# A graph-attention layer on eight cores: masks and low halves of six chunks run in one piece behind their own chain

## The chip, the cores and the metric

The kernel runs on the 8 NeuronCores of one Trainium2 chip. Every core makes 1024 of the 8192 output rows and repeats the work on the 8192 nodes; the cores do not talk to each other. The metric is device time in microseconds (us) of the slowest core.

## The reference, cut to what matters

A layer norm with a ReLU, then a hyperbolic graph-attention layer over a dense 0/1 matrix `adj` (8192 x 8192), then a residual:

```python
h = jnp.maximum(_layernorm(x, axis=-1), 0.0)
logx = logmap0(h, c)                      # sqrtK * arccosh(x[:, :1]) * y / |y|
h_in = logmap0(proj(expmap0(concat(0, logx[:, 1:] @ W_gcn))))
h = h_in @ W_att
e = h @ a_att[:F_] + (h @ a_att[F_:]).T
att = softmax(jnp.where(adj > 0, e, MASK_FILL), axis=1)
emb = proj(elu(att @ h), c)
out = x + expmap0(sigmoid(logmap0(emb, c)), c)
```

In the softmax over a row the term `h @ a_att[:F_]` is the same for all columns and falls out. So each node j has one weight w_j, and a row of the output is a sum of w_j times the node's vector over the nodes that `adj` names.

## The kernel before, in words

The 8192 nodes are 64 tiles of 128. They are worked on in 9 chunks (`CHUNKS`): two of 4 tiles (chunks 0 and 1) and seven of 8 (chunks 2 to 8). Five engines run their own instruction lists in program order and meet through semaphores.

For each chunk c VectorE (DVE) computes the sums of the layer norm, `bn(t)` (L826), one for each tile, and joins them in `mean_sums` (L831); then one dot product for each tile, `product(t)` (L840); then `chain(c)`, some twenty small operations on 128x8 numbers (L885 to L938) that turn norms into the weights of the chunk's nodes. The chain waits for ScalarE (ACT) at four points: L885 for the two roots of the chunk (L490), L902 for a root (L498), L907 for a logarithm (L503), L922 for an exponential (L508, which itself waits for L914). Most small operations need the one just before them. L936 writes the weights `gr` and L938 their inverse.

When L936 is done, ACT writes the tile's "high half" `high(t)` (L476), a float16 copy of the scaled node vectors in `g`. DVE makes from the integer edges the masks, `mask(t)` (L849, in `ring`), and the "low half" `low(t)` (L1004): what float16 lost of the high half. So `low(t)` waits for `high(t)`. TensorE (PE) multiplies both halves of a tile with its mask (L714 and L715) once mask, low half and three more columns written by GpSimd (POOL) are there. Tiles go through PE in order, 768 of the core's 1024 rows first (`tile_a`); a second pass (`tile_b`, L722) does the other 256.

ACT's order in chunk c: the ReLUs of chunk c+1 (L465) between the four small functions of chain c, the last of which is L508; then six squares of chunk c+1 (L471), then the highs of chunk c with the last two squares between the first highs, and then the roots of chunk c+1 (L485, L490).

The object of the change is DVE's order. `chain(c, others)` takes, between its small operations, the next piece of work from the generator `others` (a "filler"): three in front of L885, and seventeen more at the calls of `next(others, None)`. `between(c)` yields the fillers. Before the change these are, in this order: mask and low of each tile of chunk c-1; `bn` of chunk c+2 (and its `mean_sums`); `product` of chunk c+1. What the chain has not used runs behind it. At some tiles a step of `bound_vector` goes along (L978, L981, and once L986 to L990): a small iteration that takes turns with PE (L697), on numbers that only the end needs.

POOL issues the loads of the edges (L386, and L391 for the second pass) and does some ten small operations behind each L938. SyncE (SP) loads the node vectors.

Of the kernel before, what the change touches and what calls it, by code (L numbers as in the profile page):

```python
# [39 lines left out]
CHUNKS = ((0, 4), (4, 8)) + tuple((a, a + 8) for a in range(8, TILES, 8))  # L40
# [54 lines left out]
def chunk_of(t):  # L95
    return next(c for c, (a, b) in enumerate(CHUNKS) if t < b)


def gnn_kernel(nc, x_nodes, x_rows, adj_a, adj_b, w_gcn, weights, out):
    with ExitStack() as ctx:  # L100
# [199 lines left out]
        def h_tile(t):  # L300
            return xs[:, t % XRING, :]
# [5 lines left out]
        def mask_tile(t):  # L307
            return ring[:, t % (RING * GA), :]


        BOUND_TILES = [4 + BOUND_EVERY * i for i in range(BOUND_STEPS + 1)]
        BOUND_END = BOUND_TILES[-1] + 2 * BOUND_EVERY
        BOUND_LAG = 6
# [499 lines left out]
        def _(dve):  # L813
# [9 lines left out]
            def bn(t):  # L823
                if t in [a for a, _ in CHUNKS]:
                    dve.wait_ge(x_loaded[chunk_of(t)], 16)
                stats.go(dve.bn_stats(st[:, t, :], h_tile(t)))  # L826

            def mean_sums(c):
                cs = slice(*CHUNKS[c])
                stats.settle()  # L830
                dve.scalar_tensor_tensor(out=nsum[:, cs], in0=st[:, cs, 1], scalar=-1.0, in1=st[:, cs, 4],  # L831
                                         op0=ALU.mult, op1=ALU.subtract).then_inc(sums_ready, 1)

            def product(t):

                dve.wait_ge(h_ready, t + 1)
                if t == 0:
                    dve.wait_ge(v_ready, 1)
                after(dve, hv_ready, t - 1)
                dve.scalar_tensor_tensor(out=junk_v[:, t % 2, 1:D], in0=h_tile(t)[:, 1:D], scalar=1.0,  # L840
                                         in1=v[:, 1:D], op0=ALU.mult, op1=ALU.mult,
                                         accum_out=hv[:, t:t + 1]).then_inc(hv_ready, 1)

            def mask(t):

                if t == CHUNKS[chunk_of(t)][0]:
                    dve.wait_ge(adj_loaded[chunk_of(t)], 16)
                edges = mask_tile(t)[:, 0:ROWS_A]
                dve.tensor_scalar(edges, edges, 0.0, beta[:, t:t + 1], ALU.is_gt, ALU.mult).then_inc(mask_ready, 1)  # L849
# [6 lines left out]
            def mask_b(t):  # L856
                if t % GB == 0:
                    dve.wait_ge(adjb_loaded[t // GB], 16)
                dve.tensor_scalar(adjb[:, t, :], adjb[:, t, :], 0.0, beta[:, t:t + 1], ALU.is_gt, ALU.mult)\  # L859
                   .then_inc(maskb_ready, 1)  # L860
# [111 lines left out]
            def bound_vector():  # L972


                for i in range(BOUND_STEPS):
                    dve.wait_ge(bound_ready, i + 1)
                    dve.wait_ge(bound_step, i + 1)
                    step.go(dve.tensor_scalar(sc[:, 6:8], bound_ps, 1.0, -1.0, ALU.min, ALU.add))  # L978
                    yield
                    step.settle()  # L980
                    dve.tensor_tensor(steps[:, i + 1, :], steps[:, i, :], sc[:, 6:8], ALU.add).then_inc(bound_step, 1)  # L981
                    yield
                dve.wait_ge(bound_ready, BOUND_STEPS + 1)

                dve.wait_ge(bound_step, BOUND_STEPS + 1)
                step(dve.tensor_scalar(sc[:, 6:8], bound_ps, -BOUND_LEVEL, 0.0, ALU.add, ALU.min))  # L986

                dve.scalar_tensor_tensor(out=sc[:, 9:11], in0=steps[:, BOUND_STEPS, :], scalar=sc[:, 1:2], in1=bound_ps,
                                         op0=ALU.mult, op1=ALU.mult, accum_out=sc[:, 4:5]).then_inc(bound_ends, 1)
                dve.scalar_tensor_tensor(out=sc[:, 6:8], in0=sc[:, 6:8], scalar=1.0, in1=sc[:, 6:8],  # L990
                                         op0=ALU.mult, op1=ALU.mult, accum_out=sc[:, 5:6]).then_inc(bound_ends, 1)

            def bound_norms():

                dve.wait_ge(bound_summed, 1)
                dve.wait_ge(bound_ends, 2)
                step.go(dve.tensor_scalar(sc[:, 6:7], bound_sums[:, 0:1], NORM_FLOOR2, None, ALU.max))

                step(dve.tensor_scalar(sc[:, 7:8], bound_sums[:, 1:2], -BOUND_LEVEL ** 2, 0.0, ALU.add, ALU.max))
                dve.sem_inc(bound_squares, 1)  # L1000

            def low(t):
                dve.wait_ge(high_ready, t + 1)
                dve.scalar_tensor_tensor(out=g[:, t, 1, :], in0=h_tile(t), scalar=gr[:, t:t + 1], in1=g[:, t, 0, :],  # L1004
                                         op0=ALU.mult, op1=ALU.subtract).then_inc(low_ready, 1)

            def between(c):


                if c:  # L1010
                    for t in range(*CHUNKS[c - 1]):
                        mask(t)
                        yield
                        low(t)
                        yield
                        if t - BOUND_LAG in BOUND_TILES or t - BOUND_LAG - 1 in BOUND_TILES:
                            next(bound, None)
                        if t - BOUND_LAG == BOUND_END:
                            bound_norms()
                if c + 2 < len(CHUNKS):  # L1020
                    for t in range(*CHUNKS[c + 2]):
                        bn(t)
                        yield
                    mean_sums(c + 2)
                if c + 1 < len(CHUNKS):
                    for t in range(*CHUNKS[c + 1]):
                        product(t)
                        yield
                for t in range(*MASKS_B.get(c, (0, 0))):
                    mask_b(t)  # L1030
                    yield

            def ends():

                step.go(dve.tensor_reduce(sc[:, 12:13], tv, AX.X, ALU.max, apply_absolute_value=True))
                step.go(dve.tensor_reduce(sc[:, 13:14], tv, AX.X, ALU.max))

                dve.wait_ge(bound_roots, 1)
                step.go(dve.reciprocal(sc[:, 6:7], sc[:, 6:7]))
                step(dve.tensor_scalar(sc[:, 7:8], sc[:, 7:8], BOUND_SLACK, 1.0 / SAFE_NORM, ALU.add, ALU.mult))  # L1040
                step.go(dve.tensor_tensor(sc[:, 7:8], sc[:, 7:8], sc[:, 6:7], ALU.mult))
                step.go(dve.scalar_tensor_tensor(out=tmp, in0=r_, scalar=-BOUND_LEVEL / SAFE_NORM, in1=hs,
                                                 op0=ALU.mult, op1=ALU.mult))
                step.settle()
                step.go(dve.tensor_scalar(c_, c_, sc[:, 7:8], 2.0, ALU.mult, ALU.add))
                step.settle()
                step(dve.scalar_tensor_tensor(out=tmp, in0=tmp, scalar=sc[:, 6:7], in1=c_, op0=ALU.mult, op1=ALU.add))
                step.go(dve.tensor_scalar(sc[:, 12:13], sc[:, 12:13], 1.0 / WIDE_T, None, ALU.mult))
                dve.tensor_reduce(sc[:, 14:15], tmp, AX.X, ALU.max).then_inc(ends_ready, 1)
# [10 lines left out]
            bound = bound_vector()  # L1060
            for c, (a, b) in enumerate(CHUNKS):
                others = between(c)
                chain(c, others)
                for _ in others:
                    pass
            ends()
            for t in range(*CHUNKS[-1]):
                mask(t)
# [235 lines left out]
```

## Time and profile before

| what | us |
|---|---|
| device time, median of 3 runs (lowest to highest) | 198.38 (197.82 to 198.86) |
| device time of the profiled execution | 198.46 |
| span of its slowest core, core 4 (all cores) | 196.9 (194.7 to 196.9) |
| DVE busy in the span | 150.4 |
| PE busy in the span | 144.5 |
| ACT busy in the span | 122.1 |

The device time holds 1.6 us more than the span of the slowest core. The times in the rows below count from the start of that core's span. A busy time says how long an engine had an instruction, not that it set the pace.

### The profile page before, as it was taken

How to read it: one execution, taken by the hardware profiler on the slowest of the kernel's cores; microseconds unless marked ns; L12 is line 12 of the kernel's file. 1: busy time of each engine (PE TensorE's matmuls, PEld its weight loads, DVE VectorE, ACT ScalarE, POOL GpSimd, SP SyncE). 2: the span in 40 equal slices, each digit the busy share in tenths (PEclk: the TensorE clock that was granted, in tenths of full speed). 3: DMA queues.
4: the chain of work that ended last, by engine and by line, in shares of the span. 5: the costliest groups of instructions: out<-in, count | busy, mean ns of one | idle time of the engine just before them, and what ended most of it. 6: DMA issues, size and time to landing. Idle time of an engine off the chain costs nothing.

```text
span 196.9 us, 4414 instructions; the slowest of 8 cores (194.7 to 196.9 us)
## 1 busy us (share of the span) xinstructions
PE 144.5 (73%) x883; PEld 96.9 (49%) x895; DVE 150.4 (76%) x708; ACT 122.1 (62%) x456; POOL 32.7 (17%) x103
## 2 busy tenths in 40 slices
PE   0049078397299999699997997999989999973000
PEld 0047034264156665456654554555778888862000
DVE  0389778998699999999999986899977890276141
ACT  3083699989889789598787984330113268914840
POOL 1260040404204113213434040120000000000000
PEclk9999958859969999889999999999999999998555
DMA  5899999999999999999999999999160000004001
GB/s 118 228 315 217 165 232 260 211 167 206 233 139 228 207 165 264 166 163 161 162 146 154 178 166 167 170 140 137 26 213 1 2 3 0 3 7 158 3 2 58
DMA packets 13216, 28.26 MB, mean 144 GB/s; under 512 B 512, under 2 KB 10752, under 8 KB 12288
## 3 DMA queue, kind: packets, MB, share of 16 engines
q0 software_dynamic: 9488, 16.78, 58.0%
q1 hardware_dynamic: 3408, 10.49, 16.3%
q10 hardware_dynamic: 288, 0.66, 1.5%
q8 instruction: 10, 0.16, 0.3%
q14 instruction: 22, 0.18, 0.3%
HBM read 43.65 MB, written 1.05 MB: 227 GB/s over the span
## 4 chain that ended last, share of the span: by engine, by line
DVE 36%; issue 27%; ACT 22%; DMA 5%; PE 4%; DVEq 2%; ACTq 1%
ACT g L476 9%; DMA adjb<-weights 5%; DVE adjb L859 5%; DVE g L1004 5%; ACT xs L465 3%; DVE ring L849 3%; ACT junk_a L471 3%; DVE st L826 2%; DVE xs L1107 2%; PE psum L752 1%; DVE xs L1160 1%; DVE junk_v L840 1%; ACT junk_v L609 1%; PE psum L722 1%; PE psum L674 1%
## 5 line engine op out<-in xcount | busy, mean ns | idle before, releaser
L714 PE MATMUL psum<-ring,g 128*128 128x512 bf16 x244 | 89.1, 405 | 14.2 <-DVE g L1004 7.7
L715 PE MATMUL psum<-ring,g 128*128 128x259 bf16 x256 | 74.1, 289 | 0.7
L714 PEld LDWEIGHTS psum<-ring,g 128*128 128x128 f16 x256 | 27.3, 107 | 49.0 <-issue 23.6
L465 ACT ACTIVATE xs<-xs,s 128x256 f32<-128x256 f32 x64 | 31.6, 495 | 6.2 <-DVE s L831 6.2
L476 ACT ACTIVATE g<-xs,s 128x256 f16<-128x256 f32 x64 | 27.8, 495 | 4.7 <-DVE s L936 4.7
L1004 DVE SCALAR_TENSOR_TENSOR g<-xs,s,g 128x256 f16<-128x256 f32 x64 | 30.4, 474 | 0.4 <-ACT g L476 0.4
L722 PE MATMUL psum<-adjb,g 128*128 128x256 bf16 x256 | 29.2, 273 | 0.0
L826 DVE BATCH_NORM_STATS2 st<-xs 128x6 f32<-128x256 f32 x64 | 23.6, 410 | 6.4 <-DMA xs<-x_nodes 6.4
L715 PEld LDWEIGHTS psum<-ring,g 128*128 128x128 f16 x256 | 26.1, 102 | 4.8
L849 DVE TENSOR_SCALAR ring<-ring,s 128x768 bf16<-128x768 bf16 x64 | 26.6, 416 | 0.6 <-issue 0.2
L722 PEld LDWEIGHTS psum<-adjb,g 128*128 128x128 f16 x256 | 25.0, 98 | 3.9
L471 ACT ACTIVATE junk_a<-xs 128x255 bf16<-128x255 f32 x64 | 25.6, 401 | 0.0
L840 DVE SCALAR_TENSOR_TENSOR junk_v<-xs,v 128x255 bf16<-128x255 f32 x64 | 23.8, 418 | 0.7 <-issue 0.4
L420 POOL CAST ring<-s 128x8 bf16<-128x8 f32 (+1 forms) x9 | 2.0, 222 | 68.2 <-DVE s L938 68.2
L577 ACT ACTIVATE xs<-xs,e 128x256 f32<-128x256 f32 x8 | 4.1, 509 | 14.4 <-DVE e L1100 14.4
L859 DVE TENSOR_SCALAR adjb<-adjb,s 128x256 bf16<-128x256 bf16 x64 | 12.8, 274 | 0.0
L697 PE MATMUL psum<-e,gram 128*128 128x1 f32 x64 | 8.7, 257 | 5.3 <-DVE e L981 5.3
L697 PEld LDWEIGHTS psum<-e,gram 128*128 128x128 f32 x64 | 8.7, 210 | 7.0 <-issue 6.7
L465 ACT ACTIVATION_READ_ACCUMULATOR xs<-xs,s 128x1 f32 x64 | 12.0, 188 | 0.0
L471 ACT ACTIVATION_READ_ACCUMULATOR junk_a<-xs 128x1 f32 x64 | 11.9, 186 | 0.0
L571 ACT ACTIVATE xs<-psum,sc 128x512 f32<-128x512 f32 (+1 forms) x3 | 1.7, 613 | 15.6 <-DVE sc L1079 12.5
L386 POOL DMA_DIRECT2D ring<-adj_a x9 | 8.3, 922 | 17.7 <-PE psum L715 10.7
(148 smaller groups left out, 160.5 us busy)
## 6 DMA issues: line engine op xcount, KB each, us to landing
ring<-adj_a POOLq DMA_DIRECT2D x7, 1536.0 KB, 33.4
xs<-x_nodes SPq DMA_DIRECT2D x7, 1024.0 KB, 9.9
adjb<-adj_b POOLq DMA_DIRECT2D x8, 512.0 KB, 17.0
ring<-adj_a POOLq DMA_DIRECT2D x2, 768.0 KB, 16.4
xs<-x_nodes SPq DMA_DIRECT2D x2, 512.0 KB, 8.5
xs<-x_rows SPq DMA_DIRECT2D x1, 1024.0 KB, 8.4
out_rows<-xs SPq DMA_DIRECT2D x1, 768.0 KB, 4.0
adjb<-weights ACTq DMA_DIRECT2D x1, 384.0 KB, 7.0
```

What stands on the lines that cost most here:

```text
L465: act.activation(h_tile(t), h_tile(t), ACT.Relu, bias=nsum[:, t:t + 1], scale=2.0, accum_out=hs[:, t:t + 1]).then_inc(h_ready, 1)
L471: act.activation(junk_a[:, t % 2, 1:D], h_tile(t)[:, 1:D], ACT.Square, accum_out=ny2[:, t:t + 1]).then_inc(h_squared, 1)
L476: act.activation(g[:, t, 0, :], h_tile(t), ACT.Copy, scale=gr[:, t:t + 1]).then_inc(high_ready, 1)
L697: ins = pe.matmul(bound_ps[:, h:h + 1], gram[:, f, h * P:(h + 1) * P], steps[:, i, f:f + 1], start=(f == 0), stop=(f == DH - 1))
L714: pe.matmul(acc_a[h][0], lhs, mask[:, 0:BANK], **flags)
L715: i = pe.matmul(acc_a[h][1], lhs, mask[:, BANK:ROWS_A + MEANS], **flags)
L722: i = pe.matmul(acc_b[h], g[:, t, part, h * P:(h + 1) * P], adjb[:, t, :], start=(t == 0 and part == 0), stop=(t == TILES - 1 and part == 1))
L826: stats.go(dve.bn_stats(st[:, t, :], h_tile(t)))
L840: dve.scalar_tensor_tensor(out=junk_v[:, t % 2, 1:D], in0=h_tile(t)[:, 1:D], scalar=1.0, in1=v[:, 1:D], op0=ALU.mult, op1=ALU.mult, accum_ ...
L849: dve.tensor_scalar(edges, edges, 0.0, beta[:, t:t + 1], ALU.is_gt, ALU.mult).then_inc(mask_ready, 1)
L859: dve.tensor_scalar(adjb[:, t, :], adjb[:, t, :], 0.0, beta[:, t:t + 1], ALU.is_gt, ALU.mult)\
L1004: dve.scalar_tensor_tensor(out=g[:, t, 1, :], in0=h_tile(t), scalar=gr[:, t:t + 1], in1=g[:, t, 0, :], op0=ALU.mult, op1=ALU.subtract).the ...
```

## The change

For chunks 0 to 5 the masks and low halves of a chunk's tiles run in one piece directly behind that chunk's own chain and its leftover fillers. They are no longer the first fillers of the next chunk's chain. Chunks 6 and 7 keep the old place: chains 7 and 8 still take the tiles of the chunk before them as fillers. Nothing is added to or taken from the work.

```diff
+            def tiles(c):
+                for t in range(*CHUNKS[c]):
+                    mask(t)
+                    yield
+                    low(t)
+                    yield
+                    if t - BOUND_LAG in BOUND_TILES or t - BOUND_LAG - 1 in BOUND_TILES:
+                        next(bound, None)
+                    if t - BOUND_LAG == BOUND_END:
+                        bound_norms()
+
             def between(c):
 
 
-                if c:
-                    for t in range(*CHUNKS[c - 1]):
-                        mask(t)
...
+                if c >= len(CHUNKS) - 2:
+                    yield from tiles(c - 1)
                 if c + 2 < len(CHUNKS):
                     for t in range(*CHUNKS[c + 2]):
                         bn(t)
...
                 chain(c, others)
                 for _ in others:
                     pass
+                if c < len(CHUNKS) - 3:
+                    for _ in tiles(c):
+                        pass
             ends()
```

Two places show what moves; on the other engines the order of the instructions stays as it was. The first is DVE at the end of chain 3, whose last two operations are L936 and L938. Before, `bn` rows (BN_STATS) stand between the last steps, and `bn`, `mean_sums` and eight products (junk_v) behind them; the masks (ring) and low halves (g) at the end are those of chunk 3, at the start of chain 4:

```order
L929 TENSOR_SCALAR s<-s 128x8
L826 BN_STATS st<-xs 128x6
L933 TENSOR_TENSOR s<-s 128x8
L826 BN_STATS st<-xs 128x6
L936 TENSOR_TENSOR s<-s 128x8
L938 RECIPROCAL s<-s 128x8
L826 BN_STATS st<-xs 128x6 x5
L831 SCALAR_TENSOR_TENSOR s<-st 128x8
L840 SCALAR_TENSOR_TENSOR junk_v,s<-xs,v 128x255 x8
L849 TENSOR_SCALAR ring<-ring,s 128x768
L1004 SCALAR_TENSOR_TENSOR g<-xs,s,g 128x256
```

Now, at the same place, the last filler is a product behind L922; the steps from L926 to L936 follow one another with nothing between, and the chunk's masks and low halves come at once:

```order
L922 SCALAR_TENSOR_TENSOR s<-s 128x8
L840 SCALAR_TENSOR_TENSOR junk_v,s<-xs,v 128x255
L926 TENSOR_SCALAR s<-s 128x8
L929 TENSOR_SCALAR s<-s 128x8
L933 TENSOR_TENSOR s<-s 128x8
L936 TENSOR_TENSOR s<-s 128x8
L938 RECIPROCAL s<-s 128x8
L849 TENSOR_SCALAR ring<-ring,s 128x768
L1004 SCALAR_TENSOR_TENSOR g<-xs,s,g 128x256
```

So sixteen mask and low operations moved from inside chain 4 to a place ahead of it, and fourteen `bn`, `mean_sums` and product operations moved from behind L938 to places ahead of it.

The second place is DVE between chain 6 and chain 7, where the new order meets the old one. Before, from the last steps of chain 6 to the first operation of chain 7, L885, which waits for ACT's roots:

```order
L936 TENSOR_TENSOR s<-s 128x8
L938 RECIPROCAL s<-s 128x8
L826 BN_STATS st<-xs 128x6 x5
L831 SCALAR_TENSOR_TENSOR s<-st 128x8
L840 SCALAR_TENSOR_TENSOR junk_v,s<-xs,v 128x255 x8
L849 TENSOR_SCALAR ring<-ring,s 128x768
L1004 SCALAR_TENSOR_TENSOR g<-xs,s,g 128x256
L849 TENSOR_SCALAR ring<-ring,s 128x768
L885 RECIPROCAL s<-s 128x8
```

Now the same stretch:

```order
L936 TENSOR_TENSOR s<-s 128x8
L938 RECIPROCAL s<-s 128x8
L849 TENSOR_SCALAR ring<-ring,s 128x768
L1004 SCALAR_TENSOR_TENSOR g<-xs,s,g 128x256
L849 TENSOR_SCALAR ring<-ring,s 128x768
L885 RECIPROCAL s<-s 128x8
```

Between L938 and L885 two masks and one low half are left; from L885 on both orders are alike to the end.

## Rows read from the trace of the kernel before

**Rows 1.** The page, busy us of each engine, share of the span, instructions

```profile
PE 144.5 (73%) x883; PEld 96.9 (49%) x895; DVE 150.4 (76%) x708; ACT 122.1 (62%) x456; POOL 32.7 (17%) x103
```

**Rows 2.** Waits, whole span: waiting engine and line, releaser, total us, times, longest

```profile
PE psum L714 <- DVE g L1004: 7.7, 5, 3.7
DVE s L885 <- ACT s L490: 5.4, 4, 2.3
PE psum L697 <- DVE e L981: 5.3, 2, 3.7
```

**Rows 3.** Chain that ended last, 126 to 144 us: start, us, what

```profile
139.50 2.23 DVE adjb L859 x11
```

**Rows 4.** Timeline of PE, end of the first pass: start, us, operation

```profile
140.16 0.60 PE L715 MATMUL psum<-ring,g 128*128 128x259 bf16 x2
```

**Rows 5.** Timeline of DVE, chain 0 and the first tiles; idle before in brackets

```profile
17.02 1.07 DVE L826 BATCH_NORM_STATS2 st<-xs 128x6 f32<-128x256 f32 x3
...
21.60 0.42 DVE L840 SCALAR_TENSOR_TENSOR junk_v<-xs,v 128x255 bf16<-128x255 f32 x1
...
21.95 0.15 DVE L910 TENSOR_TENSOR s<-s 128x4 f32<-128x4 f32 x1
22.27 0.16 DVE L914 TENSOR_TENSOR s<-s 128x4 f32<-128x4 f32 x1 [0.17 <-DVE s L910]
22.45 0.18 DVE L918 RECIPROCAL xs<-s 128x4 f32<-128x4 f32 x1
22.84 0.16 DVE L922 SCALAR_TENSOR_TENSOR s<-s 128x4 f32<-128x4 f32 x1 [0.21 <-ACT s L508]
23.10 0.17 DVE L926 TENSOR_SCALAR s<-s 128x4 int32<-128x4 int32 x1
...
23.92 0.16 DVE L936 TENSOR_TENSOR s<-s 128x4 f32<-128x4 f32 x1
...
24.89 0.48 DVE L1004 SCALAR_TENSOR_TENSOR g<-xs,s,g 128x256 f16<-128x256 f32 x1 [0.41 <-ACT g L476]
25.29 0.42 DVE L849 TENSOR_SCALAR ring<-ring,s 128x768 bf16<-128x768 bf16 x1
```

**Rows 6.** Timeline of DVE, chains 4, 6, 7 and 8

```profile
67.04 0.75 DVE L849 TENSOR_SCALAR ring<-ring,s 128x768 bf16<-128x768 bf16 x1
...
97.27 0.15 DVE L914 TENSOR_TENSOR s<-s 128x8 f32<-128x8 f32 x1
...
97.87 0.15 DVE L986 TENSOR_SCALAR sc<-psum 128x2 f32<-128x2 f32 x1
...
98.64 0.42 DVE L849 TENSOR_SCALAR ring<-ring,s 128x768 bf16<-128x768 bf16 x1 [0.21 <-issue]
...
106.65 0.19 DVE L885 RECIPROCAL s<-s 128x8 f32<-128x8 f32 x1
...
119.63 0.20 DVE L885 RECIPROCAL s<-s 128x8 f32<-128x8 f32 x1 [1.86 <-ACT s L490]
```

**Rows 7.** Timeline of DVE, masks of two neighbouring tiles of the last chunk

```profile
128.22 0.41 DVE L849 TENSOR_SCALAR ring<-ring,s 128x768 bf16<-128x768 bf16 x1
...
128.94 0.41 DVE L849 TENSOR_SCALAR ring<-ring,s 128x768 bf16<-128x768 bf16 x1
```

**Rows 8.** Timeline of ACT, chains 6 and 7

```profile
97.52 0.21 ACT L508 ACTIVATE s<-s 128x8 f32<-128x8 f32 x1 [0.43 <-DVE s L914]
...
99.67 0.40 ACT L471 ACTIVATE junk_a<-xs 128x255 bf16<-128x255 f32 x1
...
114.93 0.51 ACT L476 ACTIVATE g<-xs,s 128x256 f16<-128x256 f32 x1 [0.75 <-DVE s L936]
...
115.74 0.49 ACT L476 ACTIVATE g<-xs,s 128x256 f16<-128x256 f32 x1
```

**Rows 9.** Timeline of POOL: a small operation of chunk 0, an issue of an edge load

```profile
25.02 0.41 POOL L422 CAST ring<-s 128x4 bf16<-128x4 f32 x1
...
66.68 0.95 POOL L386 DMA_DIRECT2D ring<-adj_a  x1 [4.25 <-PE psum L715]
```

More of the change, by code:

```diff
@@ L1005, in low @@
                                          op0=ALU.mult, op1=ALU.subtract).then_inc(low_ready, 1)
-            def between(c):
-                if c:
-                    for t in range(*CHUNKS[c - 1]):
-                        mask(t)
[L1013 to L1019, printed above, removed]
+            def tiles(c):
[8 more added lines that the diff above has]
+                        bound_norms()
+            def between(c):
+                if c >= len(CHUNKS) - 2:
+                    yield from tiles(c - 1)
                 if c + 2 < len(CHUNKS):
```

## The prediction

> **What bounds the kernel now.** I read the page first: DVE is busy 73 to 76% of the span, and so is PE, with ACT at 62% [rows 1]. No share decides it, so the next view is the chain that ended last, around the end of the first pass. There the path runs on DVE, through the masks of the second pass, until 139.50 + 2.23 = 141.7 us [rows 3], and the evictions follow from DVE's numbers. PE had ended its last tile of the first pass at 140.16 + 0.60 = 140.8 us [rows 4], 0.9 us earlier. So PE is close, but what ends the stage is the order of DVE, together with ACT where DVE waits for it. The list of waits says where that is: DVE stands 5.4 us at L885 for ACT's roots, in four places [rows 2]; the one in chain 8 is 1.86 us [rows 6]. PE waits 7.7 us for low halves and 5.3 us for the iteration's step L981 [rows 2], all of it ahead of the last chunks.
>
> This gives the frame of the sum. From L885 of chain 7 to the end both orders are alike, and DVE or what it waits for sets the end. So the change in time is the shift of that one L885, which now starts at 106.65 [rows 6]. I follow DVE from chunk 0 to it.
>
> **From the start of a chain to L936.** Chain 0 of the kernel before already has the new form: no masks to fill with, only `bn` and products. It takes from 17.02 to 23.92 [rows 5], 6.90 us, with four products, since chunk 1 has four tiles. From chain 1 on there are eight, at 0.35 each (21.60 to 21.95 [rows 5]). One goes behind L910, where the step to L914 now takes 0.32 with 0.17 of it idle [rows 5]; filled, it is 0.07 + 0.35 = 0.42, so +0.10. Two go behind L918: from L914 to L922 it takes 0.57 now, 0.21 of it a wait for ACT [rows 5]; with two products and about 0.1 for each of the two operations 0.90, so +0.33. One goes behind L922, 0.26 from L926 now [rows 5]: 0.42, so +0.16. With 0.1 for eight columns in place of four this is 7.6 us. The last three steps (L926 to L936) have no filler left and take 0.82 us in chain 0 [rows 5], 0.27 each. I see no other wait for ACT in this block: its ReLUs of the next chunk come ahead of the small functions, so the products find them done.
>
> What the row shows of a step without filler is 0.27 us where the operation itself lasts 0.17 [rows 5]. If only those 0.17 counted, three steps in six chains would take 1.8 us less; I go by the row, and give that bound one chance in ten, inside the forecast. The Trainium skill, VectorE: DVE Perf Modes, section The DRAIN you can't avoid, says that a following operation waits for the pipe to empty in any case and that the semaphore costs nothing extra. By that rule the sum would be 202.4; the rows of this case speak against it.
>
> **From L936 to the first low half.** The masks can start at once, but `low` waits for `high`, and ACT has six squares to do first. L914 stands at 22.27 - 17.02 + 0.10 and some hundredths = 5.4 us after the chain's start; L508 follows it by 0.25 (97.27 [rows 6] to 97.52 [rows 8]). The sixth square starts at 99.67 and takes 0.40 [rows 8], so the highs are free to begin 2.55 us after L508, at 8.2 us. That is later than L936 at 7.6. One high lasts 0.51 [rows 8], and 0.1 us passes to DVE: the first low half starts 8.8 us after the chain's start. Its mask is over by about 8.1, so DVE stands 0.7 us. In chunk 0 the same wait is there already, 0.41 [rows 5].
>
> **The piece itself.** Mask and low half of a tile take 128.94 - 128.22 = 0.72 us [rows 7]. The second high starts 0.81 us behind the first (114.93 to 115.74 [rows 8]), with a square between, so the second and third low half wait some 0.15 together. Eight tiles end at 8.8 + 0.15 + 7 x 0.72 + 0.40 = 14.4 us. Four small steps of the iteration add about 0.3 (an estimate from their rows' neighbours, under 0.1 each).
>
> One cost is not in the rows as it will be. POOL issues a load for 0.95 us from 66.68 [rows 9], and the mask that starts at 67.04 beside it lasts 0.75 [rows 6] where masks take 0.41 [rows 7]: 0.34 more. In the new order the loads of chunks 2 to 5 fall into the piece, where every second operation is a mask, and so do POOL's small operations behind L938. The bound below is nothing: the mask at 25.29 lasted 0.42 [rows 5] while POOL's operation of 25.02 was beside it and took 0.41 [rows 9]. The bound above is 0.34 for each of eight masks, 2.7 us a chunk. I take one such hit a chunk, 0.3, which is what the row of the same load shows. The Trainium skill, SBUF — State Buffer, section Who interferes with whom, says that a DVE operation in a two-port mode and a POOL operation shut each other out for whole instructions, whichever starts first; the mask beside the load agrees, and it would fit the upper bound as well.
>
> So a chunk of eight takes 15.0 us from one chain's start to the next.
>
> **Adding up.** Chunk 0: its first low half stays at 24.89 [rows 5]; with 0.40 and three tiles at 0.72 chain 1 starts at 27.45. Chunk 1 has four tiles: 8.8 + 0.40 + 0.15 + 3 x 0.72 = 11.5, so chain 2 starts at 38.95. Chains 3, 4 and 5 start 15.0 later each: 53.95, 68.95, 83.95. The iteration's last step comes in chunk 5 and takes 98.64 - 97.87 = 0.77 [rows 6] in place of a pair's 0.15, so chain 6 starts at 83.95 + 15.0 + 0.6 = 99.55.
>
> **Where the two orders meet.** Chain 6 does the products of chunk 7 and the last `bn` ahead of L936; before, they stood behind it and covered ACT. Now chain 7 follows at once, runs two masks and a low half, and waits at L885 for the roots. ACT starts the highs of chunk 6 at 99.55 + 8.2 = 107.75. From the first high to L885, when DVE waits for it, is 119.63 [rows 6] - 114.93 [rows 8] = 4.70. So L885 of chain 7 starts at 112.45, with over 3 us of standing ahead of it. Against 106.65 that is +5.8.
>
> The profiled execution took 198.46 and lies 0.1 over the median of the runs. 198.46 + 5.8 = 204.3; against the median 204.2, which I take: 2.9% slower. What stalls later shift with it: PE's last low halves, the masks of the second pass and the evictions. PE's earlier start on chunks 2 to 5 gives nothing back, since PE does not end the stage. The loads cost nothing: the masks of a chunk are wanted at nearly the times of before, and no wait for edges is among DVE's.
>
> A chunk's steps at L978 need PE's answer to an earlier tile. No wait of DVE for it is among the long ones. With the tiles in one piece PE has less time for its answer; the bound below is nothing, the bound above the mirror of it, PE's longest wait for L981, 3.7 us once [rows 2]. I take nothing, since the tile asked for lies six tiles back.
>
> **The rivals.**
> - *PE is the bound, and the earlier low halves free it: faster.* PE is 73% busy and waits 7.7 + 5.3 = 13.0 us [rows 2]; without these, except the longest of 3.7 at chunk 1, whose tiles hardly come earlier, it is 9.3 less: 189.1. It decides only if PE's last tile ends later than DVE's numbers at 141.7; it ended at 140.8 [rows 3, 4], and the last chunks, where no wait goes, set both. Chance 0.07.
> - *ACT is further ahead than I think.* If the squares were done and no low half waited, five chunks save 0.7 + 0.15 each, 4.25 us: 199.9; if the steps without filler took only the 0.17 of the operation too, 1.8 less, 198.1. Against it: the six squares stand behind L508 in ACT's order. Chance 0.14, half of it within 0.5% of before.
> - *Masks and POOL shut each other out, or DVE waits for PE.* At 2.7 us instead of 0.3 in four chunks it is 9.6 more, 213.8; with the one wait of 3.7 it is 207.9. Chance 0.10.
> - That the change does nothing is excluded: the order of DVE differs from chunk 0 on.
>
> **How the numbers follow.** The forecast has 0.69. Its own spread is from 201.3 (no hit by POOL, 1.2 less, and the steps at 0.17, 1.8 less) to 207.6 (the wait of 3.7 once, less some of it covered). Outside lie the far ends of the rivals, about 2 in 10, so this is also the range. A measurement of this kernel tells about 0.5%, 1 us, from no change. Faster by more: 0.07; within: 0.07; slower: 0.86.
>
> **What would show it.** In the profile after: L936 of chain 3 about 61.5; a wait of some 0.7 us at the first L1004 of each of chunks 1 to 5, for ACT's L476; steps of 0.27 from L926 to L936; the chains 2 to 6 starting near 39.0, 54.0, 69.0, 84.0 and 99.6; one wait of over 3 us at L885 in chain 7, released by L490, and that L885 at 112.5; from there the rows of before, 5.8 us later. I would be wrong if PE's last tile ends behind DVE's numbers, if chunks take 14.2 us or less, or if the wait in chain 7 is not there.

## The result and the profile after

The changed kernel takes 204.78 us (median; 204.44 to 205.35), the kernel before 198.47 beside it: ratio 1.0327, 95% interval 1.0298 to 1.0356. It is slower by 3.3%, 0.6 us more than the 204.2 that were forecast. The page of the changed kernel, its slowest core and the busy times, beside [rows 1]:

```profile
span 203.3 us, 4426 instructions; the slowest of 8 cores (201.6 to 203.3 us)
PE 146.0 (72%) x895; PEld 97.3 (48%) x895; DVE 152.7 (75%) x708; ACT 121.4 (60%) x456; POOL 32.6 (16%) x103
```

The work is the same, and so are the busy times within 2.3 us; the span is 6.4 longer. The list of waits (waiting engine and line, releaser, total us, times, longest), beside [rows 2]:

```profile
PE psum L714 <- DVE ring L849: 11.1, 5, 3.4
DVE s L885 <- ACT s L490: 5.1, 2, 3.3
PE psum L714 <- DVE g L1004: 4.6, 3, 2.4
DVE g L1004 <- ACT g L476: 4.4, 7, 0.7
PE psum L697 <- DVE e L981: 3.3, 4, 1.1
```

Two rows say most of it. DVE now waits for the high halves seven times, 4.4 us, and its waits at L885 are fewer but still 5.1 us: four became two, and the longest is 3.3. PE now waits for masks, 11.1 us in five places, where low halves had been its longest wait.

DVE in chunk 3, from the first operation of its chain to that of the next (start, us, operation; idle before in brackets):

```profile
54.89 1.06 DVE L826 BATCH_NORM_STATS2 st<-xs 128x6 f32<-128x256 f32 x3
...
61.77 0.17 DVE L926 TENSOR_SCALAR s<-s 128x8 int32<-128x8 int32 x1
62.04 0.17 DVE L929 TENSOR_SCALAR s<-s 128x8 int32<-128x8 int32 x1
62.31 0.17 DVE L933 TENSOR_TENSOR s<-s 128x8 f32<-128x8 f32 x1
62.58 0.17 DVE L936 TENSOR_TENSOR s<-s 128x8 f32<-128x8 f32 x1
...
63.80 0.48 DVE L1004 SCALAR_TENSOR_TENSOR g<-xs,s,g 128x256 f16<-128x256 f32 x1 [0.65 <-ACT g L476]
...
66.65 0.74 DVE L849 TENSOR_SCALAR ring<-ring,s 128x768 bf16<-128x768 bf16 x1
...
70.02 1.07 DVE L826 BATCH_NORM_STATS2 st<-xs 128x6 f32<-128x256 f32 x3
```

Three steps of 0.27 without filler, one stand of 0.65 for the first high half, one mask lengthened to 0.74, and a chunk that takes 70.02 - 54.89 = 15.13. POOL issues a load beside that long mask:

```profile
66.28 0.95 POOL L386 DMA_DIRECT2D ring<-adj_a  x1
```

Then the place where the orders meet. DVE at the end of chunk 6 and in front of chain 8:

```profile
109.81 0.48 DVE L1004 SCALAR_TENSOR_TENSOR g<-xs,s,g 128x256 f16<-128x256 f32 x1 [0.65 <-ACT g L476]
110.22 0.41 DVE L849 TENSOR_SCALAR ring<-ring,s 128x768 bf16<-128x768 bf16 x1
113.89 0.20 DVE L885 RECIPROCAL s<-s 128x8 f32<-128x8 f32 x1 [3.26 <-ACT s L490]
...
126.89 0.20 DVE L885 RECIPROCAL s<-s 128x8 f32<-128x8 f32 x1 [1.86 <-ACT s L490]
```

and ACT over the same 4 us:

```profile
109.21 0.49 ACT L476 ACTIVATE g<-xs,s 128x256 f16<-128x256 f32 x1
...
110.80 2.48 ACT L476 ACTIVATE g<-xs,s 128x256 f16<-128x256 f32 x6
113.19 0.29 ACT L485 ACTIVATE s<-s,tiny 128x16 f32<-128x16 f32 x1
113.58 0.22 ACT L490 ACTIVATE s<-s 128x16 f32<-128x16 f32 x1
```

DVE stands while ACT, without a pause, makes the highs of chunk 6 and only then the roots of chunk 7.

To see where the time was lost, count L885 of every chain from that of chain 0 (which itself came 0.45 later in the run after). The difference of neighbours is what a chunk took:

| chunk | before | after | lost |
|---|---|---|---|
| 0 | 8.55 | 10.44 | 1.9 |
| 1 | 11.53 | 11.83 | 0.3 |
| 2 | 12.67 | 15.15 | 2.5 |
| 3 | 13.63 | 15.13 | 1.5 |
| 4 | 13.97 | 15.13 | 1.2 |
| 5 | 14.13 | 15.75 | 1.6 |
| 6 | 14.16 | 12.00 | -2.2 |
| 7 | 12.98 | 13.00 | 0.0 |

The sum is 6.8. The rows 0, 2 and 6 do not compare like with like: the change also moved tiles, at 0.72 each, from one row to the other. Row 0 now holds two and a half tiles more and row 2 four more, and row 6 holds six and a half fewer, since chain 6 no longer carries the tiles of chunk 5; so it is shorter although it has the longest stand. Rows 1 and 3 to 5 hold as many tiles as before; row 5 also took the iteration's last step over from row 6.

These are DVE's stands for ACT in chains 1 to 3 of the kernel before:

```profile
26.56 0.18 DVE L885 RECIPROCAL s<-s 128x4 f32<-128x4 f32 x1 [0.85 <-ACT s L490]
...
29.83 0.16 DVE L902 SCALAR_TENSOR_TENSOR s<-s 128x4 f32<-128x4 f32 x1 [0.56 <-ACT s L498]
...
38.09 0.20 DVE L885 RECIPROCAL s<-s 128x8 f32<-128x8 f32 x1 [0.36 <-ACT s L490]
...
50.76 0.20 DVE L885 RECIPROCAL s<-s 128x8 f32<-128x8 f32 x1 [2.30 <-ACT s L490]
```

They are gone, 4.1 us, and new ones cost as much: 0.72 and five of 0.65 for the first high halves, and 0.33 in front of chunk 2's second low half, for which the trace names no releaser, 4.3 together. What remains of the 6.8 is the stand of 3.26 and 3.3 us. The steps without filler nearly make that up: six chains of three steps at 0.27, where a step beside a filler adds about 0.1, are 3.1.

### The profile page after: what moved, and what is told of

Read it like the earlier page. It is cut to its first block, busy times and chain, and to the rows that moved or that the text cites. A ratio compares the mean times of both kernels' runs of the same rounds, so it can differ in the third digit from the quotient of the medians.

```text
span 203.3 us, 4426 instructions; the slowest of 8 cores (201.6 to 203.3 us)
## 1 busy us (share of the span) xinstructions
PE 146.0 (72%) x895; PEld 97.3 (48%) x895; DVE 152.7 (75%) x708; ACT 121.4 (60%) x456; POOL 32.6 (16%) x103
## 4 chain that ended last, share of the span: by engine, by line
DVE 39%; issue 26%; ACT 22%; DMA 4%; PE 3%; DVEq 2%; ACTq 1%
ACT g L476 9%; DVE st L826 7%; ACT junk_a L471 6%; DVE g L1004 6%; DVE adjb L859 5%; DMA xs<-x_nodes 4%; DVE ring L849 3%; DVE junk_v L840 3%; ACT xs L465 2%; DVE xs L1113 2%; PE psum L752 1%; DVE xs L1166 1%; ACT junk_v L609 1%; PE psum L722 1%; ACT xs L600 1%
## 5 line engine op out<-in xcount | busy, mean ns | idle before, releaser
L714 PE MATMUL psum<-ring,g 128*128 128x512 bf16 x256 | 91.8, 401 | 22.2 <-DVE ring L849 11.1
L840 DVE SCALAR_TENSOR_TENSOR junk_v<-xs,v 128x255 bf16<-128x255 f32 x64 | 25.6, 421 | 0.6 <-issue 0.5
L495 ACT ACTIVATE s<-s 128x8 f32<-128x8 f32 (+1 forms) x9 | 1.9, 208 | 21.4 <-DVE s L897 21.4
L697 PEld LDWEIGHTS psum<-e,gram 128*128 128x128 f32 x64 | 9.4, 226 | 5.4 <-issue 5.1
L697 PE MATMUL psum<-e,gram 128*128 128x1 f32 x64 | 9.5, 269 | 3.3 <-DVE e L981 3.3
L674 PE MATMUL psum<-adjb 128*128 128x256 f32 x4 | 2.0, 666 | 12.8 <-DVE adjb L953 12.8
```

The costliest lines, as they stand in the source:

```text
L697: ins = pe.matmul(bound_ps[:, h:h + 1], gram[:, f, h * P:(h + 1) * P], steps[:, i, f:f + 1], start=(f == 0), stop=(f == DH - 1))
L714: pe.matmul(acc_a[h][0], lhs, mask[:, 0:BANK], **flags)
```

## The experiments

All are built from the changed kernel, unless it says otherwise. Ratios are to the kernel before, measured beside them, with 95% intervals.

**1. One piece only.** Chunk 5 alone runs in one piece.

```diff
-                if c >= len(CHUNKS) - 2:
+                if c and c != 6:
                     yield from tiles(c - 1)
...
-                if c < len(CHUNKS) - 3:
+                if c == 5:
```

> Only chunk 5 runs its masks and low halves in one piece behind its chain; chunks 0 to 4 are fillers of the next chain as in the kernel before, chunks 6 and 7 too. Theory: most of the loss is made once, where chain 6 finds no tiles left and chain 7 must wait. Chain 5 still has its leftovers behind L938, so its first low half waits for nothing; chain 6 then has three steps without filler (0.6), a first low half that waits 0.65 for L476, and L885 of chain 7 waits 3.3 for L490. L885 of chain 7 is 13.0 behind the start of chain 6, as in the changed kernel. Chain 6 starts 5.8 later than before, since eight tiles of 0.72 come ahead of it; before, its first operation was about 91.4. So L885 of chain 7 is at 91.4 + 5.8 + 13.0 = 110.2, 3.5 later than 106.65, and the time about 202.0 (201.5 to 202.6). Rival: the loss is spread evenly over the six pieces, 6.3 / 6 = 1.05 each: 199.5, with no wait over 1.5 in chain 7.

Measured: 201.90 us, 1.0194 (1.0171 to 1.0216). DVE in chain 6 and 7 of that kernel:

```profile
106.14 0.48 DVE L1004 SCALAR_TENSOR_TENSOR g<-xs,s,g 128x256 f16<-128x256 f32 x1 [0.66 <-ACT g L476]
...
110.24 0.20 DVE L885 RECIPROCAL s<-s 128x8 f32<-128x8 f32 x1 [3.28 <-ACT s L490]
```

One piece, with the place where the orders meet, costs 3.9 us of the 6.3. The loss is not shared out evenly: most of it comes as soon as one chain finds no tiles left and the next one starts at once. L885 came at the 110.2 expected in part by luck: counted from chain 0, which started 0.34 earlier here than before, it is 3.9 later, not 3.5.

**2. The first three pieces.** Chunks 0 to 2 in one piece, the old order from chain 4 on.

```diff
-                if c >= len(CHUNKS) - 2:
+                if c >= 4:
                     yield from tiles(c - 1)
...
-                if c < len(CHUNKS) - 3:
+                if c < 3:
```

> Only chunks 0 to 2 run their masks and low halves in one piece; chain 3 finds no tiles, and from chain 4 on the order is that of the kernel before. Theory: the place where the orders meet moves to chain 4 and costs there what it costs in chain 7 of the changed kernel: L885 of chain 4 lies 13.0 behind the start of chain 3, with a stand of 3.3 ahead of it released by L490, that is 3.1 later than before, counted from chain 0's L885. Nothing is given back after it: time 201.2 (200.8 to 201.8). Rival: DVE's stands of the kernel before in these chunks (0.85, 0.56, 0.36, 2.30) go away and pay for the piece, or the later chunks give the loss back: below 199.5. Second rival: without a meeting of the orders the loss is 1.0 a chunk and there is no stand over 1.5 in chain 4.

Measured: 200.53 us, 1.0139 (1.0115 to 1.0164). DVE, L885 of chain 4:

```profile
67.33 0.20 DVE L885 RECIPROCAL s<-s 128x8 f32<-128x8 f32 x1 [3.26 <-ACT s L490]
```

The stand goes with the place where the orders meet, with the same 3.26. Counted from chain 0, this L885 is 3.1 later than before, as expected; 0.4 of that came back later, so the time lies a little under the range named. Three pieces here cost 2.7 us, less than the one at the end in experiment 1: the stands of the kernel before in these chunks did go away, and they paid for a part, not for all.

**3. Masks ahead of the low halves.** In a piece two masks run ahead.

```diff
+                for t in range(a, a + ahead):
+                    mask(t)
+                    yield
+                for t in range(a, b):
+                    if t + ahead < b:
+                        mask(t + ahead)
+                        yield
+                    low(t)
...
-                    for _ in tiles(c):
+                    for _ in tiles(c, 2):
```

> As the changed kernel, but inside a piece the masks run two tiles ahead of the low halves (mask, mask, mask, low, mask, low, ...). Theory: the wait of the first low half for ACT's L476 is DVE's idle time on the path, and two masks of 0.41 fill it: 0.33 to 0.41 in chunk 0 and 0.65 to 0.72 in each of chunks 1 to 5, 0.33 more at chunk 2's second low half, together 4.2. L885 of chain 7 at about 109.7, its wait still 3.3, the time 200.6 (200.2 to 201.2). Rival: ACT sets the cycle of 15.1 us; then the wait turns up again at L885 of the next chain or at a later low half, and the time is 204.3 to 205.3.

Measured: 201.32 us, 1.0167 (1.0143 to 1.0192): some 3.4 better than the changed kernel, of 4.2 expected. Chunks 3 and 4 take 14.48 in place of 15.13, the 0.65. Chunk 2 takes 15.1 as before. There DVE's first low half no longer waits, but a step of the iteration does:

```profile
46.96 0.48 DVE L1004 SCALAR_TENSOR_TENSOR g<-xs,s,g 128x256 f16<-128x256 f32 x1
...
52.56 0.16 DVE L978 TENSOR_SCALAR sc<-psum 128x2 f32<-128x2 f32 x1 [0.78 <-PE psum L697]
```

and PE is at that moment still busy with its answer:

```profile
50.68 1.70 PE L697 MATMUL psum<-e,gram 128*128 128x1 f32 x8
```

So the wait for ACT was on the path. What took its place in chunk 2 goes with PE's clock. PE had stood for 5.43 us, and it came back slow:

```profile
48.15 0.58 PE L714 MATMUL psum<-ring,g 128*128 128x512 bf16 x1 [5.43 <-POOL ring L423]
```

From 46 to 54 us the granted clock was 0.50, the lower level, and the answer took 1.70; in chunk 3, at a clock of 1.00, the same eight operations took 0.95 to 1.02 and DVE did not wait for them, though its stand for ACT was gone there too. The difference, some 0.7, is nearly the whole wait of 0.78; no run changes the clock alone.

**4. Work put into the stand.** Four tiles of chunk 6 also run behind chain 6.

```diff
-                    yield from tiles(c - 1)
+                    yield from tiles(c - 1, 4 if c == len(CHUNKS) - 2 else 0)
...
-                if c < len(CHUNKS) - 3:
-                    for _ in tiles(c):
+                if c < len(CHUNKS) - 2:
+                    for _ in tiles(c, 0, 4 if c == len(CHUNKS) - 3 else None):
```

> As the changed kernel, but the first four tiles of chunk 6 also run in one piece behind chain 6, and chain 7 takes only the other four as fillers. Theory: the wait of 3.3 at L885 of chain 7 is set by ACT, which needs 4.7 us from its first high half of chunk 6 to the roots of chunk 7. Work put into that gap fills it (the wait falls to about 0.4) but L885 of chain 7 stays at 113.9; chain 7 then has four fillers fewer, three or four steps without one, so its L936 comes about 0.8 earlier, and L885 of chain 8, 5.0 behind that, waits 3.3 in place of 1.86. Time 204.0 (203.6 to 204.6). Rival: the gap is DVE's idle time, and filling it moves all that follows: 201.8, with the wait in chain 8 still near 1.9.

Measured: 204.79 us, 1.0332 (1.0297 to 1.0367), no gain where 0.8 was expected. L885 of chain 7 and of chain 8, and a later operation of DVE:

```profile
113.00 0.20 DVE L885 RECIPROCAL s<-s 128x8 f32<-128x8 f32 x1 [0.18 <-ACT s L490]
...
125.19 0.20 DVE L885 RECIPROCAL s<-s 128x8 f32<-128x8 f32 x1 [3.26 <-ACT s L490]
...
138.51 0.28 DVE L1058 TENSOR_REDUCE sc<-psum 3x1 f32<-3x128 f32 x1 [0.97 <-PE psum L729]
```

The stand is filled in chain 7 and back at the same length in chain 8. L885 of chain 7 lies 95.45 behind that of chain 0 with work in the gap and 95.43 without. The 0.8 that chain 8 gained, as expected, went to a wait for PE that was not expected.

**5. Half of PE's products.** In the first pass PE leaves out the products of the low halves.

```diff
-                    for part in range(2):
+                    for part in range(1):
...
-                        flags = dict(start=(t == 0 and part == 0), stop=(t == TILES - 1 and part == 1))
+                        flags = dict(start=(t == 0 and part == 0), stop=(t == TILES - 1 and part == 0))
```

> As the changed kernel, but TensorE multiplies only the high half of each tile in the first pass: the products of the low halves with the first 768 rows are left out, half of TensorE's work in that pass. DVE still makes the low halves, and TensorE still waits for them. Theory: DVE and its waits for ACT set the end of the pass; chain starts and L885 of chain 7 at 113.9 stay within 0.3, and the time within 0.6 of 204.8. Rival: TensorE bounds the pass; with half its products gone the time falls by 5 us or more, below 200.

Measured: 207.23 us, 1.0471 (1.0437 to 1.0504): slower by 2.4 than with the full work. DVE's L885 of chain 7:

```profile
113.63 0.20 DVE L885 RECIPROCAL s<-s 128x8 f32<-128x8 f32 x1 [3.26 <-ACT s L490]
```

It lies 95.5 behind that of chain 0, as in the changed kernel (95.4). The edit also lowered PE's clock: from L885 of chain 0 to that of chain 7 the granted clock was 0.71 in place of 0.89, so half of the products took a quarter, not half, off PE's busy time, 55.5 us in place of 72.9. That is still 17 us less in these 95, with no effect on L885: PE's amount of work does not set the chunks' pace, which is what was asked. The 2.4 were lost later. PE stood 5.6 us for DVE and came back slow. First its row in this kernel, then the table of engines for 151 to 158 us, of the changed kernel and of this one (window, length, then busy time and count of PE, PEld, DVE, ACT and POOL, granted clock, DMA share, GB/s):

```profile
150.98 2.04 PE L738 MATMUL psum<-wj,xs 128*128 128x256 f32 x4 [5.59 <-DVE xs L1175]
```

```profile
151.00:158.00 7.00, 6.76 (x46) 5.70 (x47) 4.62 (x22) 1.02 (x2) 0.00 (x0) 1.00 0.00 0
```

```profile
151.00:158.00 7.00, 7.00 (x30) 5.25 (x31) 3.00 (x15) 0.00 (x0) 0.00 (x0) 0.60 0.00 0
```

At a granted clock of 0.60, most of the time on the lower of its two levels (0.50, 1.2 GHz), PE did 30 operations where it did 46. The Trainium skill, TensorE: Matmul & The Clock Gate, Part 1, says that the low clock is the resting state and that activity releases it; this stretch agrees. So this run refutes PE as the bound of the chunks, and the 0.6 that was named for the time missed a cost of the experiment itself.

**6. Roots ahead of the highs in chunk 6.** ACT makes all eight squares, one high, the roots of chunk 7, then seven highs.

```diff
+                FIRST = {6: 1}
+                n_sq = 8 if c in FIRST else 6
...
                 for i, t in enumerate(range(a, b)):
                     high(t)
+                    if c in FIRST and i + 1 == FIRST[c]:
+                        root_logs(c + 1)
+                        roots(c + 1)
```

> As the changed kernel, but ScalarE in chunk 6 alone makes all eight squares of chunk 7, one high half of chunk 6, then the roots of chunk 7, and then the other seven high halves. Theory: L885 of chain 7 stands 3.3 because ScalarE's highs lie between its squares and those roots; with the roots ahead L885 comes as soon as DVE has its two masks and a low half, some 10.5 behind the start of chain 6 in place of 13.0. The first low half waits 0.7 longer. L885 of chain 7 2.3 to 2.5 earlier, the time 202.4 (202.0 to 203.4, the upper end if TensorE is then the later one). Rival: the stand belongs to the order of DVE, and the high halves that now come later are waited for instead, in chain 7's low halves: 204.8 (204.2 to 205.4).

Measured: 204.23 us, 1.0311 (1.0291 to 1.0331): 0.5 less than the changed kernel where 2.4 was expected, and not clear of the intervals. DVE in this kernel, whose chain lies 8 lines lower (L893 is L885, L910 is L902):

```profile
110.62 0.48 DVE L1012 SCALAR_TENSOR_TENSOR g<-xs,s,g 128x256 f16<-128x256 f32 x1 [1.45 <-ACT g L476]
...
111.35 0.19 DVE L893 RECIPROCAL s<-s 128x8 f32<-128x8 f32 x1
...
116.11 0.17 DVE L910 SCALAR_TENSOR_TENSOR s<-s 128x8 f32<-128x8 f32 x1 [2.00 <-ACT s L498]
```

and ACT:

```profile
110.92 2.90 ACT L476 ACTIVATE g<-xs,s 128x256 f16<-128x256 f32 x7
...
115.80 0.19 ACT L498 ACTIVATE s<-s 128x8 f32<-128x8 f32 x1
```

L885 came 2.5 earlier, counted from chain 6's, without any stand, and then DVE stood 2.0 us for the next function of ACT that it needs. From L508 of chain 6 at 106.66 to L498 ACT paused nowhere. So neither expectation holds; the time lies at the lower end of the rival's range, but no low half of chain 7 waited, which was its reason. What stands behind the 3.26 is ACT's whole queue from one chain to the next, and one function moved ahead in it delays the others.

**7. Masks as fillers of the chain's tail.** The masks of the first two tiles fill the steps behind L929 and L933, and the masks stay three ahead.

```diff
                 next(others, None)
+                next(late, None)
                 step.settle()
...
+                own_tiles = tiles(c, 3) if c < len(CHUNKS) - 3 else iter(())
+                chain(c, others, own_tiles)
```

> As the changed kernel, but in chunks 0 to 5 the masks of the first two tiles are fillers behind L929 and L933 of their own chain (they need nothing later than L926), a third stands behind L938, and in the piece the masks stay three tiles ahead of the low halves. Theory: a chunk of eight loses 0.6 in steps without filler and 0.65 to 0.8 in the first low half's wait, both go, and the chunk takes 13.8 in place of 15.13; five such chunks and chunk 0 give 6.0 to 6.8. L885 of chain 7 still waits 3.3. Time 198.4 (197.8 to 199.4). Rival: only the wait is covered, as in the kernel with masks two ahead, and the steps without filler cost only the 0.17 of the operation: 201.3. Second rival: ScalarE sets a cycle of 14.5 or more, with waits at L885 of chains 3 to 6: 201 or above.

Measured: 199.67 us, 1.0099 (1.0073 to 1.0125). DVE at the end of chain 2 (lines lie up to 3 lower):

```profile
44.80 0.17 DVE L930 TENSOR_SCALAR s<-s 128x8 int32<-128x8 int32 x1
44.91 0.42 DVE L849 TENSOR_SCALAR ring<-ring,s 128x768 bf16<-128x768 bf16 x1
45.24 0.16 DVE L935 TENSOR_TENSOR s<-s 128x8 f32<-128x8 f32 x1
45.32 0.41 DVE L849 TENSOR_SCALAR ring<-ring,s 128x768 bf16<-128x768 bf16 x1
45.65 0.16 DVE L939 TENSOR_TENSOR s<-s 128x8 f32<-128x8 f32 x1
...
52.14 0.16 DVE L981 TENSOR_SCALAR sc<-psum 128x2 f32<-128x2 f32 x1 [0.90 <-PE psum L697]
```

A step with a mask in it takes 0.44 and 0.41, where a step alone takes 0.27 and a mask 0.33 from start to start: the mask costs 0.14 to 0.17 there. Chunks 3 and 4 take 13.87 in place of 15.13, near the 13.8 expected, but not for the two reasons named alone. With three masks ahead POOL's load falls beside low halves, and no mask is lengthened:

```profile
64.86 1.27 DVE L1007 SCALAR_TENSOR_TENSOR g<-xs,s,g 128x256 f16<-128x256 f32 x3
```

```profile
64.90 0.95 POOL L386 DMA_DIRECT2D ring<-adj_a  x1 [0.18 <-issue]
```

Of the 1.26 gained, 0.65 is the stand for the highs (experiment 3, where the masks of 0.75 remain), some 0.33 is the mask that is no longer lengthened, and the rest, some 0.28, is what filling two steps brings: by the rows above 0.10 and 0.13. This run does not tell the last two apart. Chunk 2 again gains nothing: DVE waits 0.90 for PE, whose answer took 1.71 at a granted clock of 0.50 as in experiment 3, and 0.37 at a low half. This is why the time missed its range by 0.3.

**8. The same edit of ACT in the kernel before.** Roots ahead of all highs in chunk 7, and behind the first in chunk 2.

```diff
+                FIRST = {2: 1, 7: 0}
+                n_sq = 8 if c in FIRST else 6
```

> The kernel before, with its own order of DVE, but ScalarE makes all eight squares and the next chunk's roots ahead of the high halves in chunk 7, and in chunk 2 behind the first high half. Theory: the stands at L885 of chain 3 (2.30) and chain 8 (1.86) are ScalarE's order, as the one in chain 7 of the changed kernel; both fall below 0.6. TensorE has waits of 1.2 and 1.4 left behind 100 us, so it can follow by 2.6; 195.4 (194.6 to 196.4). Rival: TensorE, which ended 0.9 ahead of DVE, takes over at once: 197.3. Second rival: the high halves that come later hold up the low halves by as much: 198.0.

Measured: 194.44 us, 0.9828 (0.9803 to 0.9853): faster than both kernels. DVE, L885 of chain 3 and 8 (here L893), and the first operation behind DVE's masks of the second pass:

```profile
48.56 0.19 DVE L893 RECIPROCAL s<-s 128x8 f32<-128x8 f32 x1
...
116.30 0.19 DVE L893 RECIPROCAL s<-s 128x8 f32<-128x8 f32 x1
...
138.32 0.14 DVE L1084 TENSOR_SCALAR wide_flag<-psum 128x1 int32<-128x1 f32 x1
```

Both stands, 2.30 and 1.86, are gone. PE's last matmul of the first pass:

```profile
137.77 0.27 PE L723 MATMUL psum<-ring,g 128*128 128x259 bf16 x1
```

It ends at 138.0, 0.3 ahead of DVE, so PE followed by nearly all of it. The rows give a reason why the edit pays here and not in experiment 6, though no run takes it apart: in chunk 7 ACT has no ReLUs left to do and had stood 0.75 for L936 anyway [rows 8], and in chunk 2 of the old order DVE has masks and low halves to go on with while ACT catches up; a stand of 0.60 at L902 of chain 3 is what came back there.

**9. Its part in chunk 7 alone.**

```diff
+                FIRST = {7: 0}
```

> The kernel before with the roots of chunk 8 ahead of the high halves of chunk 7 alone; chunk 2 as before. Theory: the two edits of the kernel with both add up; from L885 of chain 7 to that of chain 8 it takes 11.0 in place of 13.0, TensorE uses up its wait of 1.4 in front of the last sixteen tiles, and the time is 196.2 (195.8 to 196.7). Rival: both were needed, since the stand in chain 3 comes first and TensorE keeps what DVE gains at the end: 197.2 or above.

Measured: 195.96 us, 0.9907 (0.9883 to 0.9930). Chunk 7's part alone gives 1.9, and with chunk 2's it is 1.5 more; chunk 2's part alone was not run. The rival, that both were needed, is refuted.

**10. Experiment 7 with the roots ahead in chunks 6 and 7.**

> The piece with masks in the tail of the chain (as the kernel with tail masks) together with the roots ahead in ScalarE's chunk 6 (behind one high half) and chunk 7 (ahead of all). Theory: the savings add up as long as TensorE follows: 198.4 less 2.4 less 1.8 is 194.2, and with TensorE's waits used up 194 to 196. Rival: TensorE becomes the bound after the first of them: 197 to 198.

Measured: 197.42 us, 0.998 (0.996 to 1.000). It is the best of the new order and no more than equal to the kernel before. The roots ahead in chunk 6 moved the stand to L902 (1.98 us), as in experiment 6; so the sum of 194.2, which counted 2.4 for it, does not hold. The rival's 197 to 198 fits as a number, its reason only in part: DVE waits 0.90 and 0.61 for PE's answers in chunks 2 and 3, but in chunks 6 and 7 PE still had waits of 2.3 and 2.2 us.

## Why the prediction was right, and which terms were off

- *What bounds the stage.* "DVE or what it waits for sets the end", and PE gives nothing back: held. Experiment 5 took half of PE's products away and L885 of chain 7 stayed. PE is near, as [rows 3, 4] said: in experiment 4 it took the 0.8 that DVE had gained. That all of PE's waits of before lie ahead of the last chunks was misread: 1.17 us lies ahead of 106.54 and 1.36 ahead of 120.41, where PE waits for low halves of chunks 6 and 7; in experiment 8 both are gone.
- *The frame.* Shift of L885 of chain 7, the same shift behind it: held, 6.8 there and 6.8 at chain 8. The profiled runs differ by 204.89 - 198.46 = 6.4, since the first chain began 0.45 later and the end of the program came 0.9 sooner behind DVE's last operation (L1160 before, L1166 after). Neither was in the sum, so it is luck that the time came within 0.6 us where the shift itself was 1.0 off.
- *Start of a chain to L936, 7.6.* Measured 62.58 - 54.89 = 7.7. In chunk 1 it was 7.8, which with the rest made that chunk 11.8, not 11.5.
- *The steps without filler.* 0.27 each, as the row of before said, so the bound of 0.17 fell. The Trainium skill's rule (VectorE: DVE Perf Modes, The DRAIN you can't avoid), with its 202.4, fell with it: the steps at 61.77 to 62.58 show 0.27 from start to start. What filling a step brings is read from experiment 7's rows, 0.10 to 0.13.
- *The first low half waits 0.7.* Measured 0.65 to 0.72 in chunks 1 to 6 (in chunk 6 it lies ahead of the longest stand and costs nothing by itself); experiment 3 shows that it was on the path.
- *POOL's hit.* One mask each of 0.74, 0.75 and 0.75 beside the issue of the load in chunks 3, 4 and 5, 0.33 more than a free one. In chunk 2 there was none: the masks from 51.05 and 51.84 lie beside the issue of 51.15, which lasts 0.95, and kept 0.41 and 0.42. POOL's small operations in the same piece lengthened no mask. The Trainium skill's section (SBUF — State Buffer, Who interferes with whom) lets either engine be the one that is shut out; chunks 3 to 5 agree, and the second mask of chunk 2 does not. The one hit that was taken held in three chunks of four, and the upper bound, one for each mask, fell.
- *A chunk of eight, 15.0.* Measured 15.13 to 15.15 in chunks 2 to 4 (in chunk 2 by luck, with a stand of 0.33 that was not in the sum in place of the hit by POOL), and 15.75 with the iteration's last step, where 15.6 was said.
- *The place where the orders meet.* Over 3 us of standing at L885 of chain 7: 3.26, released by L490. Experiment 2 shows that it goes where the orders meet, and experiment 1 that one piece with its meeting costs 3.9 of the 6.3. The prediction sized it by ACT's rows, 4.70 from the first high to L885, and that held (109.21 to 113.89). It told it as DVE's order meeting ACT's roots; experiments 4 and 6 add that ACT's whole queue stands behind it, and that neither filling the stand nor moving the roots ahead gains that time.
- *The size.* 5.8 was summed, 6.8 measured at L885, of which 0.3 is chunk 1, 0.4 the chunks 2 to 4, and the rest is the 0.1s of chunks 5 and 6; 6.3 remained in the times.
- *DVE waits for PE at L978*, taken as nothing: true of the changed kernel, where PE's clock was 1.00 from 50 to 56 us. In chunk 2 of experiments 3 and 7 it is 0.78 and 0.90, at a clock of 0.50. That the tile asked for lies six tiles back was no safe reason.

The rival that ACT is further ahead, at 199.9, can be priced now: without the stands experiment 3 took 201.3.

## What to carry to other kernels

Work that fills a chain's waits is worth more than its own length: putting it behind the chain keeps the busy time and adds the chain's steps and its waits for other engines. A stand for an engine that pauses nowhere between two waits turns up at the next one when it is filled or its releaser is moved ahead (experiments 4 and 6); where that engine has slack, or the waiting one has other work to go on with, the same edit paid (experiment 8). And where two orders meet, look there first: a part of the change alone can cost more than half of the whole.

## What the runs showed of the chip

Less work made a kernel slower: with half of the products left out, TensorE stood 5.6 us and then ran at a granted clock of 0.60 for some 7 us, where it had 1.00, and 2.4 us were lost. A saving on DVE went the same way: where TensorE had stood 5.43 us, it came back at 0.50, and DVE waited 0.78 for an answer that took 1.70 in place of 0.95. A mask that started 0.37 us into a load's issue on POOL took 0.74 in place of 0.41; one that started 0.69 into it took 0.42, as did masks beside POOL's small operations, and low halves beside an issue took no longer either.
